# A graph layer on one core: the base term in pieces between edge groups, short last groups, padded second-layer weights

## The edit

The base term is no longer written ahead of group 0. `acc` is cleared, and the base term is added in 13 pieces of up to four node columns (4 x 125 nodes), one piece behind the window sum of each of groups 2 to 14. The node layout of `x_all`, `h_all` and the table is 50 consecutive nodes per partition, so `x` is loaded a second time by blocks for the last addition. The groups are 82 of ten tiles and two of five. The bounds of the groups are laid out in 96 rows. `W2` has 128 columns, the last 32 of them zero. `edge_t` is one array, `dst_rows` comes over ScalarE's queue, and the edge rest's product is made earlier.

```diff
+LAST_TILES = 5
-LN_BLOCKS = 2
+LN_COLS = 10
+BASE_COLS = 4
+BASE_FROM = 2
+BOUND_ROWS = 96
...
+def group_sizes(tiles):
+    ends = 2 * LAST_TILES
+    whole = (tiles - ends) // GROUP_TILES
+    return [GROUP_TILES] * whole + [LAST_TILES] * ((tiles - whole * GROUP_TILES) // LAST_TILES)
...
-        w2 = sb("w2", [D + 1, D])
+        w2 = sb("w2", [D + 1, WINDOW])
...
-        x_dram = x.rearrange("(w p i) d -> p w (i d)", p=NP, i=RUN)
+        x_dram = x.rearrange("(p j) d -> p (j d)", p=NP)
+        x_by_block = x.rearrange("(w p i) d -> p w (i d)", p=NP, i=RUN)
...
+                if g == BASE_FROM + BASES:
+                    sp.wait_ge(table_stored, 16 * len(spread) * LN_CHUNKS)
+                    for a, b in spread:
+                        sp.dma_start(x_blocks[a:b, :, :], x_by_block[a:b, :, :]).then_inc(x_again_in, 16)
...
-            for w in range(BLOCKS):
-                pe.wait_ge(h_done, w // LN_BLOCKS + 1)
...
+            def turn_base(k):
+                j0, j1 = base_steps[k]
+                pe.wait_ge(h_done, (j1 - 1) // LN_COLS + 1)
+                if k >= 1:
+                    pe.wait_ge(h_turned_copied, k)
+                for j in range(j0, j1):
+                    mm = pe.transpose(work_ps[0:D, (j - j0) * NP:(j - j0 + 1) * NP], h_all[:, j * D:(j + 1) * D],
+                                      ident[0:NP, 0:NP])
+                mm.then_inc(h_turned, 1)
+
+            def make_base(k):
+                n = (base_steps[k][1] - base_steps[k][0]) * NP
+                pe.wait_ge(h_turned_copied, k + 1)
+                pe.wait_ge(acc_summed, pe.snap(window))
+                pe.matmul(z_ps[0:D, 0:n], w1[:], h_turned_sb[k % 2][:, 0:n], start=True, stop=True).then_inc(base_made, 1)
+
             for g in range(GROUPS):
...
+                if BASE_FROM < g <= BASE_FROM + BASES:
+                    pe.wait_ge(base_added, g - BASE_FROM)
+                sum_windows(g, sizes[g] + (g == LAST), first, last)
+                if BASE_FROM <= g < BASE_FROM + BASES:
+                    turn_base(g - BASE_FROM)
                 if g + 2 < GROUPS:
                     edge_features(g + 2)
+                if BASE_FROM <= g < BASE_FROM + BASES:
+                    make_base(g - BASE_FROM)
...
-                    mm = pe.matmul(edge_ps[c % 2][c // 2 % 2][0:NP, i * D:(i + 1) * D], hidden_nodes[:, c, i, :],
+                    mm = pe.matmul(edge_ps[c % 2][c // 2 % 2][0:NP, i * D:i * D + WINDOW], hidden_nodes[:, c, i, :],
                                    w2[:], start=True, stop=True)
...
+            nc.vector.memset(acc[:], 0.0).then_inc(acc_summed, 1)
             dve.wait_ge(dst_rows_in, 16)
...
-            for w in range(BLOCKS):
-                for part in range(2):
-                    runs = range(0, 4) if part == 0 else range(4, RUN)
-                    dve.wait_ge(z_made, 2 * w + part + 1)
-                    nc.vector.tensor_copy(acc_nodes[:, w, runs.start:runs.stop, :],
-                                          z_ps[0:D, 0:len(runs) * NP].rearrange("f (i p) -> f i p", p=NP)
-                                          ).then_inc(acc_ready, 1)
...
+            def add_base(k):
+                j0, j1 = base_steps[k]
+                dve.wait_ge(base_made, k + 1)
+                dve.wait_ge(acc_summed, dve.snap(window))
+                nc.vector.tensor_tensor(acc_nodes[:, j0:j1, :], acc_nodes[:, j0:j1, :],
+                                        z_ps[0:D, 0:(j1 - j0) * NP].rearrange("f (j p) -> f j p", p=NP),
+                                        ALU.add).then_inc(base_added, 1)
...
+                sum_windows(g, sizes[g] + (g == LAST), first, last_dst)
+                if BASE_FROM <= g < BASE_FROM + BASES:
+                    add_base(g - BASE_FROM)
```

More of the change, by code:

```diff
@@ L31, in engine_spread, with gnn_layer @@
     return [(0, whole)] + ([(whole, parts)] if whole < parts else [])
-def gnn_layer(nc, x, edge_blocks, edge_tail, src_tiles, dst_tiles, dst_rows, w_edge_t, b_edge,
+def group_sizes(tiles):
+    ends = 2 * LAST_TILES
+    whole = (tiles - ends) // GROUP_TILES
+    return [GROUP_TILES] * whole + [LAST_TILES] * ((tiles - whole * GROUP_TILES) // LAST_TILES)
+def gnn_layer(nc, x, edge_t, src_tiles, dst_tiles, dst_rows, w_edge_t, b_edge,
               eps, w1_t, b1, w2_t, b2, out):
     N, D = x.shape
-    GROUPS, _, GE = edge_blocks.shape
-    TAIL = edge_tail.shape[1]
-    TILES = GROUPS * GROUP_TILES
+    E = edge_t.shape[1]
+    TILES, TAIL = E // EDGE_TILE, E % EDGE_TILE
+    sizes = group_sizes(TILES)
+    GROUPS = len(sizes)
+    LAST = GROUPS - 1
+    GE = GROUP_TILES * EDGE_TILE
     NP, RUN = NODE_PARTS, NODE_RUN
@@ L42, in gnn_layer @@
     BLOCKS = N // BLOCK
-    LN_CHUNKS = BLOCKS // LN_BLOCKS
-    LN_COLS = LN_BLOCKS * RUN
+    COLS = N // NP
     HALF = HALF_TILES * D
-    LAST = GROUPS - 1
-    assert N == BLOCKS * BLOCK and BLOCKS % LN_BLOCKS == 0 and GE == GROUP_TILES * EDGE_TILE
-    assert 0 < TAIL <= EDGE_TILE and HALF <= BANK and RUN * D <= BANK and D % 32 == 0 and D < 128
+    first_tile = [sum(sizes[:g]) for g in range(GROUPS)]
+    halves = [[(t, min(t + HALF_TILES, n)) for t in range(0, n, HALF_TILES)] for n in sizes]
+    adds_to = [sum(len(h) for h in halves[:g]) for g in range(GROUPS + 1)]
+    gathers_to = [[sum(halves[k][i][1] - halves[k][i][0] for k in range(g % GATHER_RING, g + 1, GATHER_RING)
+                       if i < len(halves[k])) for i in range(len(halves[g]))] for g in range(GROUPS)]
+    base_steps = [(j, min(j + BASE_COLS, COLS)) for j in range(0, COLS, BASE_COLS)]
+    BASES = len(base_steps)
+    LN_CHUNKS = COLS // LN_COLS
+    assert sum(sizes) == TILES and N == BLOCKS * BLOCK and COLS % LN_COLS == 0 and GROUPS <= BOUND_ROWS
+    assert 0 < TAIL and HALF <= BANK and D + WINDOW // 4 == WINDOW and (RUN - 1) * D + WINDOW <= BANK
+    assert BASE_FROM + BASES < GROUPS and BASE_COLS * NP <= BANK
     spread = engine_spread(NP)
@@ L61, in sem @@
             return ctx.enter_context(nc.semaphore(name))
-        x_all = sb("x_all", [NP, BLOCKS, RUN * D])
-        h_all = sb("h_all", [NP, BLOCKS, RUN * D])
-        stats = sb("stats", [NP, BLOCKS * RUN, 6])
+        x_all = sb("x_all", [NP, COLS * D])
+        h_all = sb("h_all", [NP, COLS * D])
+        stats = sb("stats", [NP, COLS, 6])
         raw_stats = sb("raw_stats", [128, GROUP_TILES, 6])
[L67 to L72, removed]
+        mean2 = sb("mean2", [128, COLS + GROUP_TILES])
+        gap = sb("gap", [128, COLS + GROUP_TILES])
+        spread2 = sb("spread2", [128, COLS + GROUP_TILES])
+        std = sb("std", [128, COLS + GROUP_TILES])
+        rstd = sb("rstd", [128, COLS + GROUP_TILES])
+        shift = sb("shift", [128, COLS + GROUP_TILES])
         eps_col = sb("eps_col", [128, 1])
         acc = sb("acc", [D, N + WINDOW])
-        h_turned_sb = [sb(f"h_turned_sb{b}", [D, BLOCK]) for b in range(2)]
+        h_turned_sb = [sb(f"h_turned_sb{b}", [D, BASE_COLS * NP]) for b in range(2)]
         scale_eps = sb("scale_eps", [D, 1])
@@ L80, in gnn_layer @@
         b1_col = sb("b1_col", [D, 1])
-        w2 = sb("w2", [D + 1, D])
+        w2 = sb("w2", [D + 1, WINDOW])
         ident = sb("ident", [128, 128])
         iota_sb = sb("iota_sb", [128, WINDOW])
[L84 to L87, removed]
+        dst_by_row = sb("dst_by_row", [BOUND_ROWS, dst_rows.shape[1]], I32)
+        first_last = sb("first_last", [BOUND_ROWS, 2])
+        bounds_f = sb("bounds_f", [128, 2 * BOUND_ROWS])
+        bounds_i = sb("bounds_i", [1, 2 * BOUND_ROWS], I32)
         src_all = sb("src_all", [128, TILES + 1], I32)
@@ L133, in gnn_layer @@
         h_turned_copied = sem("h_turned_copied")
-        z_made = sem("z_made")
-        acc_ready = sem("acc_ready")
+        base_made = sem("base_made")
+        base_added = sem("base_added")
+        x_again_in = sem("x_again_in")
         edges_in = [sem(f"edges_in{b}") for b in range(EDGE_RING)]
@@ L157, in gnn_layer, with chunk_of, edges_of @@
         stored = sem("stored")
-        x_dram = x.rearrange("(w p i) d -> p w (i d)", p=NP, i=RUN)
-        table_dram = h_table.rearrange("(w p i) d -> p w (i d)", p=NP, i=RUN)
+        x_dram = x.rearrange("(p j) d -> p (j d)", p=NP)
+        table_dram = h_table.rearrange("(p j) d -> p (j d)", p=NP)
+        x_by_block = x.rearrange("(w p i) d -> p w (i d)", p=NP, i=RUN)
         out_dram = out.rearrange("(w p i) d -> p w (i d)", p=NP, i=RUN)
-        acc_nodes = acc[:, 0:N].rearrange("f (w p i) -> f w i p", p=NP, i=RUN)
+        x_blocks = x_all[:].rearrange("p (w c) -> p w c", w=BLOCKS)
+        acc_nodes = acc[:, 0:N].rearrange("f (p j) -> f j p", p=NP)
         hidden_nodes = hidden[:].rearrange("f (w p i) -> f w i p", p=NP, i=RUN)
+        tail_ps = iota_ps[:, WINDOW:WINDOW + D]
         first_tiles = RAW_GROUPS * GROUP_TILES
+        def chunk_of(c):
+            return slice(c * LN_COLS * D, (c + 1) * LN_COLS * D)
+        def edges_of(g):
```

(166 more changed lines are left out.)

18 lines of the change are left out of this document (5 added, 13 removed).

## What the kernel has to compute

```python
h = relu(layernorm(x))
ea = edge_attr @ W_edge.T + b_edge
msg = relu(h[src] + ea)
aggr = segment_sum(msg, dst, 6250)
z = (1.0 + eps) * h + aggr
return x + relu(z @ W1.T + b1) @ W2.T + b2
```

## Where the time went without the edit

| What | us |
|---|---|
| Median of 3 runs | 1418.34 (1417.07 to 1418.35) |
| Profiled execution: own time / span | 1417.83 / 1415.8 |
| TensorE matmul busy | 664.6 |
| VectorE busy | 337.3 |
| ScalarE busy | 147.9 |
| GpSimd busy | 785.3 |
| Base term, first transposes to the end of its last copy | 54.9 to 117.1 |
| Gathers of table rows, first to last start | 58.99 to 1343.37 |
| Second layer's matmuls | 1390.53 to 1412.5 |

### Its profile

How to read it: one execution, slowest core, us unless ns; L and a number is a source line. 1 busy time by engine, 2 the same in 40 slices (tenths; PEclk the granted TensorE clock), 3 DMA queues, 4 the chain that set the end, 5 groups by cost and what they waited for, 6 DMA issues and landing times.

```text
span 1415.8 us, 11386 instructions
## 1 busy us (share of the span) xinstructions
PE 664.6 (47%) x3684; PEld 606.3 (43%) x3684; DVE 337.3 (24%) x680; ACT 147.9 (10%) x288; POOL 785.3 (55%) x838
## 2 busy tenths in 40 slices
PE   2354444455544444544444455544444555444477
PEld 2122443444444334444434344443333454434367
DVE  4223411222211112222111122221112212211142
ACT  4213200000000000000000000000000000000012
POOL 7322665566666655666666556666665566666600
PEclk9999666666676566666665566676666656766685
DMA  8300222222222222222222222222222222222212
GB/s 204 96 16 17 59 60 60 69 62 73 60 61 61 60 59 70 62 72 60 60 60 61 58 70 72 63 61 61 60 60 58 71 74 61 60 60 61 60 30 68
DMA packets 41466, 90.97 MB, mean 64 GB/s; under 512 B 16073, under 2 KB 19823, under 8 KB 41410
## 3 DMA queue, kind: packets, MB, share of 16 engines
q0 software_dynamic: 26592, 40.85, 13.5%
q1 hardware_dynamic: 14142, 49.28, 12.5%
q10 hardware_dynamic: 676, 0.12, 0.0%
HBM read 85.39 MB, written 4.80 MB: 64 GB/s over the span
## 4 chain that ended last, share of the span: by engine, by line
another core or an unknown queue 49%; PE 18%; issue 14%; DVE 13%; DVEq 4%; ACT 2%; DMA 0%; SPq 0%; ACTq 0%
DVE select L466 7%; PE agg_ps L359 6%; PE edge_ps L307 6%; PE z_ps L364 2%; DVEq L462 2%; DVE msg L499 2%; PE z_ps L340 2%; PE edge_ps L380 2%; DVE agg_sb L472 1%; DVEq L461 1%; ACT gathered L282 1%; DVE acc L451 1%; DVEq L463 1%; PE agg_ps L333 1%
## 5 line engine op out<-in xcount | busy, mean ns | idle before, releaser
L211 POOL DMA_INDIRECT gathered<-h_table,src_all x800 | 755.0, 944 | 530.6 <-DVE msg L499 299.0
L359 PE MATMUL agg_ps<-select,msg 128*96 128x128 f32 x1660 | 295.7, 348 | 163.1 <-issue 102.0
L359 PEld LDWEIGHTS agg_ps<-select,msg 128*96 128x96 f32 x1660 | 272.2, 223 | 158.9 <-issue 93.7
L307 PE MATMUL edge_ps<-w_edge,edge_in 97*128 97x96 f32 x1660 | 280.8, 345 | 22.1 <-DMA edge_in<-edge_blocks_dram 22.1
L364 PE MATMUL z_ps<-agg_sb,w 96*96 96x128 f32 x166 | 49.1, 388 | 513.5 <-DVE agg_sb L472 497.5
L307 PEld LDWEIGHTS edge_ps<-w_edge,edge_in 97*128 97x128 f32 x1660 | 274.9, 260 | 22.6 <-issue 22.2
L364 PEld LDWEIGHTS z_ps<-agg_sb,w 96*96 96x96 f32 x166 | 26.2, 207 | 553.9 <-DVE agg_sb L472 528.3
L472 DVE COPY agg_sb<-agg_ps 96x128 f32<-96x128 f32 x83 | 23.8, 287 | 882.2 <-remote 678.4
L288 ACT ACTIVATE msg<-msg 128x480 f32<-128x480 f32 x166 | 96.8, 603 | 1131.9 <-DVE msg L499 997.7
L466 DVE TENSOR_TENSOR select<-iota_ps,dst_rel 128x1280 f32<-128x1280 f32 (+1 forms) x83 | 123.9, 1493 | 22.6 <-issue 22.5
L499 DVE TENSOR_TENSOR msg<-edge_ps,gathered 128x480 f32<-128x480 f32 x166 | 101.4, 652 | 12.1 <-ACT gathered L282 11.3
(11 more groups left out here) (53 smaller groups left out, 100.6 us busy)
## 6 DMA issues: line engine op xcount, KB each, us to landing
edge_in<-edge_blocks_dram SPq DMA_DIRECT2D x83, 480.0 KB
gathered<-h_table,src_all POOLq DMA_INDIRECT x800
x_all<-x_dram SPq DMA_DIRECT2D x5, 420.0 KB
h_table<-h_all SPq DMA_DIRECT2D x5, 420.0 KB
out_dram<-x_all SPq DMA_DIRECT2D x10, 210.0 KB
gathered<-x_dram,src_all POOLq DMA_INDIRECT x30
dst_by_row<-dst_rows_dram SPq DMA_DIRECT2D x1, 418.2 KB
dst_all<-dst_tiles_dram SPq DMA_DIRECT2D x1, 415.5 KB
```

The costliest lines, as they stand in the source:

```text
L211: nc.gpsimd.indirect_dma_start(out=gathered[slot][:, t * D:(t + 1) * D], out_offset=None, in_=table, in_offset=bass.IndirectOffsetOnAxis(a ...
L307: mm = pe.matmul(edge_ps[g % 2][t // HALF_TILES][:, at:at + D], edge_in[g % EDGE_RING][:, t * EDGE_TILE:(t + 1) * EDGE_TILE], w_edge[:], s ...
L359: mm = pe.matmul(agg_ps[0:D, 0:WINDOW], data, select[0:rows, t, :], start=(t == 0), stop=(t == tiles - 1))
```

## Expected

GpSimd's gathers and the chain freeing their buffers were taken to pace the kernel. Start 39, second layer 8 and short groups 5, less 18 us for base pieces, gave 34 us won: 1384 us, range 1350 to 1406 us.

## Measured

Run time went up by 1.7%.

The changed kernel takes 1441.81 us (median of 8 runs, 1439.64 to 1447.62) against 1418.34 us: the ratio is 1.0168, interval 1.0153 to 1.0184. It is slower by 23.5 us where 34 us less were forecast, and lies outside the range of 1350 to 1406 us; 1.7% is clear of the spread of the runs, though less than the 2% from which two kernels are called different.

What follows compares the result with a forecast made beforehand.

Steps and rivals of the forecast that it cites:

- the old pace of 15.6 us per group: Gather cycle from group 5 to the last gather: ten gathers need about 12.5 us, the rest waits for the message add.
- The early start: Group 0 begins near 62 us without waiting for the base term; 39 of GpSimd's 42 us standstill won by group 6.
- the first restart of GpSimd immediate: At the start, GpSimd's first restart was taken as immediate, within the 39 us counted as won by group 6.
- a stop behind three groups of gathers: At the start, gathers of three groups run on end and hold the chain up, leaving 39 of 42 us won.
- The base pieces: 13 pieces put about 8 us each into a 9 us chain: 17 against 15.6 us per group, 18 us given back.
- The strongest way to the other side: Each base piece adds its 8 us to the gather cycle in full: 104 us back, about 1470 us; slower had chance 0.11.
- The padded second layer: Second layer at the kernel's end, 21.94 us at the slow clock: padding to 128 columns may bring the fast clock, 8 us.
- The short groups: At the kernel's end, two short groups drain sooner, winning 5 us.

## Looking back

### Why the prediction was wrong

**The cause of the slowdown.** The change moved VectorE's two register loads of a group's bounds from behind the message adds to the head of the group. There they open a gap of 1.25 us between the accumulator's add of one group and the message add of the next, and the message add is what lets GpSimd gather again. With only these loads moved back, the changed kernel took 1396.85 us instead of 1441.81 us; with only these loads moved ahead in the old kernel, it took 1476.44 us instead of 1418.0 us. So with the loads left where they were, the rest of the change makes the kernel 21 us (1.5%) faster, where 34 us were forecast.

**The step that failed.** The prediction summed 39 us won at the start, 8 us in the second layer and 5 us at the end, less 18 us for the base pieces. For all groups outside the base phase (those between which the pieces of the base term lie) it took over the old pace of 15.6 us per group, as if nothing of the change touched it: it has no term for the loads. It named the wait that sets that pace, GpSimd waiting for the message add, but did not read which instructions the diff put ahead of that add. The runs showed a cycle of two groups of 32.53 us in place of 31.39 us. Only one of the two gaps in a cycle counts: after a burst of twenty gathers the chain comes free, and the first message add restarts the gathers; the second is done while ten gathers still run. So 1.25 us per group became about 1.15 us per two groups, 34.5 us over 30 cycles, and 10.9 us more behind the last gather, where nothing is gathered any more and each group's chain counts in full.

**The early start: right.** 39 us were forecast, with the first restart of GpSimd immediate and a stop behind three groups of gathers. In the profiled execution the restart was immediate and group 7's gathers start 42.9 us earlier; with only VectorE's loads put back, four groups ran on end and it was 32.7 us. Without the base pieces as well, the lead in the steady cycles was 36 us.

**The base pieces: the size right, partly by luck.** 18 us were forecast: 8 us of transposes, copy, products and add put into the chain of each group, so 17 us per group against 15.6 us. Leaving the pieces out (with the loads back) saved 18.2 us, and a group with a piece took 16.9 us. In one such group of the trace it was 8.1 us from the end of the window sum's add to the end of the piece's add (295.50 to 303.60 us), but not for the reason given. The products were over 3.1 us after the window sum's add, the ten edge products among them in 2.37 us and not at the slow clock in 4.42 us; then 3.9 us passed until the piece's add began, 1.9 us after the ten gathers had ended. What held the add was not tried. In this phase GpSimd stopped after each group, for 4.7 us; in the steady cycles of the kernel before it stops after each second one, for 6.7 us. That is 1.35 us per group more, close to the 1.4 us forecast. The strongest way to the other side, 8 us per piece in full and 1470 us, did not come.

**The padded second layer: wrong, 8 us.** It was held that 128 columns may bring the fast clock, since 128-column products elsewhere had run at 121 ns. With 128 columns the layer took 22.01 us after 21.94 us. Its granted clock was 0.50 of full speed, 1.2 GHz, in both kernels, though TensorE was busy for 21.86 of 22 us in the change. The trace of the kernel before already spoke against the number of columns: its 96-column edge products ran at either clock, at 221 ns an instruction (4.42 us for 20, granted clock 0.50) and at 120 ns (granted clock 1.00):

```profile
1365.10 2.40 PE L307 MATMUL edge_ps<-w_edge,edge_in 97*128 97x96 f32 x20
```

What makes the clock rise was not tried.

**The short groups: 5 us, too much in sum.** With the loads back the stretch from the last gather to the second layer's relu fell from 45.4 to 31.9 us. But the gathers of the last five tiles had to wait for their buffer too, 6.01 us in the kernel without pieces: there the whole end was worth only 3 us beyond the early start.

Together, from the runs: 36 us won at the start and 3 us at the end, 18 us given back by the pieces and 45 us by the loads, 24 us slower; 23.5 us were measured. The 18 and the 45 us are differences between medians, so the sum has to come out; only the split into 36 and 3 us is read from traces.

### What to carry to other kernels

Find the instruction that frees the bottleneck's buffer, and read every line that a diff puts ahead of it, a scalar or register load too. Here the same two loads left VectorE idle for 0.24 us when they stood behind message adds of 1.22 us, and for 1.25 us when they stood ahead of them. Count by cycles of the waiting engine, not by groups: in the steady cycles only one of two gaps was paid. Idle time put down to "issue" right before an instruction that others wait for is worth looking up in the chain of waits.

### What the runs showed of the hardware

Two register loads with their register operations, between two short instructions of VectorE, made a gap of 1.25 us in the change (629.38 to 630.63 us); the loads and register operations themselves are 1.0 us of it. One load took about 0.3 us. Rows of one line's instructions (operation, count, ns min/median/max), in the change:

```profile
L521 DVEq TENSOR_LOAD <-bounds_i x84: 299/306/559, 59.3 to 1398.3; - x84
L521 DVEq FUSED_REGOPS  x84: 190/190/206, 59.9 to 1398.6; - x84
```

The Trainium skill (DMA: Bandwidth & Descriptors, Latency and other measured facts) gives a floor of about 600 ns for a `tensor_load` and does not say from where it reads. In this trace, where the load reads SBUF, the median is 306 ns, and the measurement decides.

VectorE and SyncE stood still in the later half of a burst of twenty gathers. In the kernel before, the sums that VectorE's next copy needed had ended at 705.2 us, and the copy began at 719.92 us, 3.7 us after the burst. SyncE's next load was issued within 0.2 us of the same moment (719.72 us), though the products that it waited for had ended at 701.2 us. In the change a wait of 17.39 us on VectorE ended at 627.87 us, 3.6 us after such a burst. In the first half of the burst VectorE had worked as usual. What holds the engines was not tried.

Behind the last gather the loads went with a lower clock. The mean granted clock from there to the second layer was 0.66 in the change (1363.1 to 1406 us) and 0.88 with VectorE's loads put back (1337.8 to 1369.7 us), and the last three ten-tile sums took 3.72, 4.05 and 4.58 us in place of 2.42 us each. So the 10.9 us that the loads cost there are more than the five gaps, 6.6 us in all. TensorE's pauses ahead of the last two of these sums were longer (2.11 and 3.58 us against 1.21 and 2.69 us); that this made the clock fall is not shown.
